# A third of each low half of the attention's running sums goes from VectorE to GpSimd

### What does this kernel compute?

```python
def step(carry, qkv):
    K_sum, KV = carry
    q_t, k_t, v_t = qkv
    K_sum = K_sum + k_t
    KV = KV + k_t[..., :, None] * v_t[..., None, :]
    num = jnp.einsum('bhd,bhde->bhe', q_t, KV)
    den = jnp.maximum(jnp.einsum('bhd,bhd->bh', q_t, K_sum), EPS)
    return ((K_sum, KV), num / den[..., None])
...
h = jax.nn.gelu(jnp.einsum('bsf,efh->bseh', x, W1) + b1)
expert_out = jnp.einsum('bseh,ehf->bsef', h, W2) + b2[None, None]
return jnp.einsum('bsef,bse->bsf', expert_out, selected)
```

### Which lines change?

VectorE subtracts only the first 768 of the 1152 columns of each low half, but for tile 0. The other 384, those of the third bank, are subtracted by GpSimd for tiles 1 to 31: in GpSimd's order behind the gather issued at the slot that goes with tile i-1, once the sums of tile i-1 are done (`cum_ps`), which is when VectorE starts apply i-1. TensorE waits for that part before the third bank of tile i. Those that write `outer` again wait for it too. The semaphores of `deviation` are merged into one for each layer, and its operations are the same.

```diff
+            if b * 2 + r > 2:
+                act.wait_ge(low_third, b * 2 - 2 + r)        # attn_keys
...
+            if b * 2 + r > 2:
+                v.wait_ge(low_third, b * 2 - 2 + r)          # attn_outer
...
-        nc.vector.tensor_tensor(low[n], outer[r], high[n].bitcast(f32), ALU.subtract).then_inc(low_ready, 1)
+        cols = slice(0, HED if b * 2 + r == 0 else THIRD)
+        nc.vector.tensor_tensor(low[n][:, cols], outer[r][:, cols], high[n].bitcast(f32)[:, cols], ALU.subtract
+                                ).then_inc(low_ready, 1)
+
+    def attn_low_third(pool, i):
+        b, r = i // 2, i % 2
+        n = kept(r, b % 2)
+        pool.wait_ge(high_ready, i + 1)
+        if r == 1 and 1 <= b <= B - 2:
+            pool.wait_ge(phi_ready, b + 2)
+        pool.wait_ge(low_ready, i + 1)
+        pool.wait_ge(cum_ps, i)
+        nc.gpsimd.tensor_tensor(low[n][:, THIRD:HED], outer[r][:, THIRD:HED], high[n].bitcast(f32)[:, THIRD:HED],
+                                ALU.subtract).then_inc(low_third, 1)
 
     NBANK, EB = 3, E9 // 3
+    THIRD = 2 * EB * D
...
         for n in range(NBANK):
             cols = slice(n * EB * D, (n + 1) * EB * D)
             o = ps[n][:, 0:EB * D]
+            if n == NBANK - 1 and i >= 1:
+                pe.wait_ge(low_third, i)
...
             for j in range(NS):
                 if j + AHEAD < NS:
                     gather(pool, j + AHEAD)
+                if j in SUMS_AT[0:NT - 1]:
+                    attn_low_third(pool, SUMS_AT.index(j) + 1)
                 for q, at in enumerate(Y_AT):
                     if j == at:
                         gathers_y(pool, q, 1)
```

More of the change, by code:

```diff
@@ L244, in build @@
     zeros_ready = sem("zeros_ready")
-    ln_stats, ln_mv, ve_ready, rstd_part, shift_part, rstd_ready, xn_ready = (
+    ln_stats, ln_mv, deviation_step, rstd_ready, xn_ready = (
         [sem(f"{name}{layer}") for layer in range(2)]
-        for name in ("ln_stats", "ln_mv", "ve_ready", "rstd_part", "shift_part", "rstd_ready", "xn_ready"))
+        for name in ("ln_stats", "ln_mv", "deviation_step", "rstd_ready", "xn_ready"))
     xT_ps, xT_ready = sem("xT_ps"), sem("xT_ready")
@@ L266, in build @@
     y_filled = sem("y_filled")
-    high_ready, low_ready = sem("high_ready"), sem("low_ready")
+    high_ready, low_ready, low_third = sem("high_ready"), sem("low_ready"), sem("low_third")
     outer_ready, cum_ps, cq_ready, sums_ready, y_ready = (
@@ L295, in deviation @@
         pool.wait_ge(ln_mv[layer], g + 1)
-        nc.gpsimd.tensor_tensor(ve[n][:, :], mv[n][:, :, 1], eps4[:, :], ALU.add).then_inc(ve_ready[layer], 1)
-        pool.wait_ge(ve_ready[layer], g + 1)
-        nc.gpsimd.tensor_tensor(rstd[n][:, :], ve[n][:, :], mhalf[:, :], ALU.pow).then_inc(rstd_part[layer], 1)
+        step = 3 * g - (layer == 0 and g > 0)
+        nc.gpsimd.tensor_tensor(ve[n][:, :], mv[n][:, :, 1], eps4[:, :], ALU.add).then_inc(deviation_step[layer], 1)
+        pool.wait_ge(deviation_step[layer], step + 1)
+        nc.gpsimd.tensor_tensor(rstd[n][:, :], ve[n][:, :], mhalf[:, :], ALU.pow).then_inc(deviation_step[layer], 1)
         if layer == 0 and g == 0:
             return
[L301 to L304, removed]
+        pool.wait_ge(deviation_step[layer], step + 2)
+        nc.gpsimd.tensor_tensor(minus[n][:, :], mv[n][:, :, 0], rstd[n][:, :], ALU.mult).then_inc(deviation_step[layer], 1)
+        pool.wait_ge(deviation_step[layer], step + 3)
         nc.gpsimd.tensor_tensor(shift[n][:, :], zero4[:, :], minus[n][:, :], ALU.subtract).then_inc(rstd_ready[layer], 1)
@@ L323, in normalise_first @@
     def normalise_first(v):
-        v.wait_ge(rstd_part[0], 1)
+        v.wait_ge(deviation_step[0], 2)
         for k in range(GT):
```

### What did one profiled run look like?

How to read it: one execution, slowest core, us unless ns; L and a number is a source line. 1 busy time by engine, 2 the same in 40 slices (tenths; PEclk the granted TensorE clock), 3 DMA queues, 4 the chain that set the end, 5 groups by cost and what they waited for, 6 DMA issues and landing times.

```text
span 351.1 us, 8932 instructions
## 1 busy us (share of the span) xinstructions
PE 335.8 (96%) x2441; PEld 299.1 (85%) x2441; DVE 318.8 (91%) x574; ACT 272.4 (78%) x773; POOL 207.4 (59%) x226
## 2 busy tenths in 40 slices
PE   8999968899999999999999999999998999999995
PEld 3888424699999999999999899999997788877875
DVE  5999989999999999998899899998969899988665
ACT  2997956968887888787787788879986878876751
POOL 3799102854334666766767688778777278864110
PEclk9999989999999999999999999999999999999999
DMA  5884497354454554555556654665642002220102
GB/s 158 240 243 104 105 422 255 101 152 135 112 161 135 154 156 150 162 157 155 157 158 157 182 151 128 182 166 153 147 112 69 0 16 54 61 54 30 33 30 62
DMA packets 47120, 47.04 MB, mean 134 GB/s; under 512 B 8528, under 2 KB 35312, under 8 KB 46816
## 3 DMA queue, kind: packets, MB, share of 16 engines
q1 hardware_dynamic: 42032, 37.23, 35.4%
q0 software_dynamic: 4320, 8.86, 10.3%
q10 hardware_dynamic: 720, 0.38, 0.5%
HBM read 32.88 MB, written 13.50 MB: 132 GB/s over the span
## 4 chain that ended last, share of the span: by engine, by line
PE 65%; DVE 15%; POOL 11%; issue 4%; DMA 3%; ACT 1%; ACTq 1%; POOLq 0%; DVEq 0%
PE banks L571 17%; PE banks L582 17%; PE banks L708 7%; PE banks L709 7%; POOL qk_exp L516 3%; POOL rstd L298 3%; PE banks L555 2%; POOL qkv L432 2%; PE banks L790 2%; DVE x_sb L873 2%; DMA qk_exp<-expert_rows,ranki 1%; PE banks L1057 1%; PE banks L331 1%; DVE qkv L925 1%; PE banks L1028 1%
## 5 line engine op out<-in xcount | busy, mean ns | idle before, releaser
L499 POOL DMA_INDIRECT xg<-xn_rows,slot_tok x71 | 76.8, 1081 | 74.8 <-PE banks L555 38.5
L599 ACT ACTIVATE xT<-banks,b1T 128x128 f32<-128x128 f32 x284 | 81.7, 375 | 17.1 <-PE banks L571 16.7
L516 POOL DMA_INDIRECT qk_exp<-expert_rows,ranki x64 | 73.7, 1152 | 19.1 <-issue 18.5
L571 PE MATMUL banks<-xgT,w 128*128 128x128 f32 x568 | 75.4, 276 | 0.1
L582 PE MATMUL banks<-w_sb,xT 128*128 x568 | 75.2, 275 | 0.1
L582 PEld LDWEIGHTS banks<-w_sb,xT 128*128 128x128 f32 x568 | 71.0, 191 | 0.4 <-issue 0.3
L571 PEld LDWEIGHTS banks<-xgT,w 128*128 128x128 f32 x568 | 69.0, 192 | 0.6 <-issue 0.6
L720 DVE TENSOR_TENSOR cq<-banks,phi 128x1152 f32<-128x1152 f32 x32 | 43.2, 1351 | 7.9 <-PE banks L709 7.0
L692 DVE TENSOR_TENSOR low<-outer,high 128x1152 fp32r<-128x1152 f32 x32 | 43.6, 1362 | 1.7 <-ACT high L686 1.7
L729 DVE TENSOR_REDUCE late<-cq 128x144 f32<-128x1152 f32 x32 | 43.0, 1345 | 0.1
L686 ACT CAST high<-outer 128x1152 fp32r<-128x1152 f32 x32 | 37.0, 1157 | 7.0 <-DVE outer L675 5.6
(11 more groups left out here) (216 smaller groups left out, 685.5 us busy)
## 6 DMA issues: line engine op xcount, KB each, us to landing
w<-in_L_ffn_W SPq DMA_DIRECT2D x71, 256.0 KB
expert_rows<-ye SPq DMA_DIRECT2D x71, 64.0 KB
expert_rows<-x_sb SPq DMA_DIRECT2D x2, 2048.0 KB, 10.5
x_sb<-in_L_attn_x SPq DMA_DIRECT2D x8, 256.0 KB, 4.1
xn_rows<-xn_all SPq DMA_DIRECT2D x8, 256.0 KB, 3.2
w_sb<-in_L_ffn_W SPq DMA_DIRECT2D x8, 256.0 KB, 4.3
out<-outer SPq DMA_DIRECT2D x7, 256.0 KB, 2.4
xg<-xn_rows,slot_tok POOLq DMA_INDIRECT x71
```

Source lines behind the costliest of these rows:

```text
L499: pool.indirect_dma_start(out=xg[n][:, :], out_offset=None, in_=xn_dram, in_offset=bass.IndirectOffsetOnAxis(ap=slot_tok[:, j:j + 1], axis ...
L516: pool.indirect_dma_start(out=y_moe[:, i, k, :], out_offset=None, in_=y_dram, in_offset=bass.IndirectOffsetOnAxis(ap=ranki[:, 0, k, i:i + ...
L571: last = nc.tensor.matmul(slot_bank(j)[:, c * P:(c + 1) * P], w1[n][:, c * P:(c + 1) * P], xgT[p][:, :], start=True, stop=True)
L599: last = nc.scalar.activation(hidT[p][:, c, :], slot_bank(j)[:, c * P:(c + 1) * P], ACT.Gelu_apprx_tanh, bias=b1T[:, ds(e * NC + c, 1)])
```

### What were the times without the change?

| | |
|---|---|
| median of 3 runs | 353.87 us (353.07 to 355.08) |
| profiled execution | 352.91 us, span 351.1 us |
| TensorE matmul busy | 335.8 us (96%) |
| VectorE busy | 318.8 us (91%) |
| ScalarE busy | 272.4 us (78%) |
| GpSimd busy | 207.4 us (59%) |
| the 32 attention tiles and 71 slots | about 68 to 264 us of the span |

### Did it help?

New time over old: 1.0319, so slower.

The changed kernel takes 364.4 us, median of 10 runs (363.58 to 366.37), against 353.34 us for the kernel before in the same sets (352.09 to 355.08): a ratio of 1.0319, 95% interval 1.0293 to 1.0345, so 11.1 us slower. The forecast was slower, 359.5 us in a range of 352.5 to 366 us.

The account below looks back on a forecast made before the run. The prediction took TensorE to set the pace and GpSimd to have no room: 20 us more work over 9.7 us of slack is 10.7 us, less 5 us of gather leeway, so 353.9 + 5.7 = 359.5 us, range 352.5 to 366 us.

Parts of the forecast that it names:

- TensorE sets the pace of the stage, and VectorE's relief is worth almost nothing.: Tile stage: TensorE busy 23.66 of 24 us; VectorE loses 14 us of work, off the path, worth at most 1.5 us.
- GpSimd has no room, and this is the main cause.: In 24 us of the stage, GpSimd's 18.96 us busy plus 0.30 us issue per operation make 24.4 us, the whole stretch.
- The sum, 20 us of new work less 9.7 us of slack.: GpSimd, 116 to 253 us: some 24 subtractions at 0.85 us, 20 us over 9.7 us of slack, 10.7 us too much.
- A gather may come 5 us late before TensorE waits.: Gathers, issued three slots ahead, may come about 5 us late before their transposes wait, leaving 5.7 us of loss.
- A subtraction that falls behind collides with VectorE.: A late GpSimd subtraction, no longer under apply, can collide with VectorE's outer products; nothing added for it beyond the range.
- The other side.: GpSimd's issue gaps and stretched gathers shrink, it keeps pace, TensorE's 1.5 us idle ends: 352.4 us; chance of faster 0.17.

Follow-up runs that it names:

- 192 columns: Changed kernel, but GpSimd subtracts 192 columns of each tile instead of 384 and VectorE 960 instead of 768: 354.69, 355.87, 360.52 and 361.74 us.

### Why the direction was right and the loss twice as large

**TensorE sets the pace of the stage, and VectorE's relief is worth almost nothing.** Right. The forecast said that 14 us off VectorE would leave the end where it was; a subtraction of 768 columns takes 0.96 us instead of 1.36, so the relief is 0.40 us and not 0.45 for each of 31 tiles, 12 us. With the third of the low halves left out altogether from tile 3 on, so that no engine did it, the kernel took 352.3 us against 353.02, a ratio of 0.9981 (0.9959 to 1.0002). VectorE's wait for the running sums grew from 7.0 to 18.2 us instead.

**GpSimd has no room, and this is the main cause.** Right, and shown by the load. Its 31 subtractions of 1.03 us come on top of a queue in which each gather takes 0.95 us or more with 0.30 us of issue ahead. With half of the expert gathers left out, 32 fewer instructions on GpSimd, the changed kernel took 350.84 us instead of 364.4, while the kernel before with the same left out took 351.56: all of the 3.2% hangs on GpSimd's load. With the subtraction on GpSimd for tiles 1 to 7 only, ahead of the expert gathers, the time was 353.29 us, ratio 1.0003. TensorE's direct wait for the third, 8.1 us in the changed kernel, is only where the lateness comes out: with GpSimd subtracting into a spare tile for which TensorE does not wait, and VectorE subtracting all columns, the kernel took 365.11 us. TensorE then stood still for 10.4 us ahead of other work, 4.4 us of it behind late tokens and late layer norm steps of GpSimd and 5.2 us behind instructions of VectorE that the subtraction had stretched.

**The sum, 20 us of new work less 9.7 us of slack.** About right, with two slips. From 116 to 264 us the trace shows 21 subtractions of 1.04 us, where the forecast counted 24 tiles (21 running sums start between 116 and 253 us in the kernel before); each with 0.02 and 0.16 us of issue around it in the place of 0.30 adds 0.92 us where 0.85 was taken, 19.3 us in all instead of 20.4. From the first gather of expert results to the last gather of tokens the changed kernel needs 146.19 us against 136.27, 9.9 us more, where 10.7 was forecast. (353.9 and 5.7 are 359.6, not 359.5 us.)

**The start of the crowded stretch.** The forecast has no term for it. TensorE is on time up to tile 10, but GpSimd is not: in the tiles without expert gathers GpSimd waits for the running sums and for phi (the keys and queries that VectorE prepares) ahead of the subtraction, up to 2.2 us each time. That is free there, but the first expert gather starts at 119.24 us instead of 116.11, so the crowded part begins 3.1 us late. With the 9.9 us the last gather of tokens starts 13.05 us late:

```profile
252.38 0.95 POOL L499 DMA_INDIRECT xg<-xn_rows,slot_tok  x1 [0.30 <-PE banks L555]
259.38 0.27 PE L555 MATMUL banks<-cst,xg 128*128 128x128 f32 x1
260.95 0.34 PE L708 MATMUL banks<-high,tri_r 128*128 128x384 f32 x1
```
(before; the changed kernel:)
```profile
265.43 0.95 POOL L499 DMA_INDIRECT xg<-xn_rows,slot_tok  x1 [0.30 <-issue]
271.03 0.27 PE L555 MATMUL banks<-cst,xg 128*128 128x128 f32 x1
272.60 0.34 PE L730 MATMUL banks<-high,tri_r 128*128 128x384 f32 x1
```

**A gather may come 5 us late before TensorE waits.** Wrong, and with the late start this is what made 5.7 us out of 11. The last gather of tokens is 13.05 us late and TensorE's last running sums 11.65 us: only 1.4 us were absorbed. Two things were wrong in it.

The size, for the gathers: the forecast gave no more for the 5 us than that a gather is issued three slots ahead. Before, the last gather started 7.0 us ahead of its transpose. Where late tokens were really waited for, in the run with the spare tile, the last three transposes came 3.8, 4.1 and 4.75 us after the start of their gathers (in the last the gather itself was stretched to 1.88 us). The leeway was 2.2 to 3.2 us. The last of them:

```profile
267.81 1.88 POOL L499 DMA_INDIRECT xg<-xn_rows,slot_tok  x1 [0.30 <-issue]
272.56 0.33 PE L555 MATMUL banks<-cst,xg 128*128 128x128 f32 x1 [0.74 <-DMA xg<-xn_rows,slot_tok]
```

And the object: what TensorE waited for in the changed kernel was never a late gather but the third of the low half, for which the forecast has no leeway at all. The description of the kernel says that a low half is made nearly two tiles ahead of its sum; the trace shows much less. Before, the last one was ready at 257.33 us and its sums started at 260.95, 3.6 us later; on GpSimd the third stands behind a gather and behind the sums of the tile before. With half the expert gathers left out, where GpSimd keeps pace, the third of tile 30 is ready at 253.22 us, 2.2 us before its bank starts, and nothing waits; in the changed kernel it is ready at 267.40 and TensorE has waited 1.18 us for it:

```profile
252.22 1.00 POOL L711 TENSOR_TENSOR low<-outer,high 128x384 fp32r<-128x384 f32 x1
255.38 0.34 PE L731 MATMUL banks<-high,tri_r 128*128 128x384 f32 x1
```
(half the gathers left out; the changed kernel:)
```profile
266.39 1.01 POOL L710 TENSOR_TENSOR low<-outer,high 128x384 fp32r<-128x384 f32 x1
267.45 0.44 PE L730 MATMUL banks<-high,tri_r 128*128 128x384 f32 x1 [1.18 <-POOL low L710]
```

With the measured 1.40 us in the place of the 5, 9.92 in the place of 10.7 and 3.13 us of late start, the forecast's sum gives the 11.65 us that were lost. This shows how the loss is made up and is no test of it, as the 1.40 is itself the difference between the two latenesses.

**A subtraction that falls behind collides with VectorE.** The mechanism was named and no price put on it. Where its subtraction falls under the multiplication by the queries, which reads PSUM, that multiplication took 1.35 us, the same as without it. Elsewhere it meets instructions of VectorE with both inputs in SBUF:

```profile
123.99 0.94 POOL L499 DMA_INDIRECT xg<-xn_rows,slot_tok  x1 [0.30 <-issue]
124.62 2.43 DVE L679 TENSOR_TENSOR outer<-phi,qkv 128x1024 f32<-128x1024 f32 x1
124.95 1.01 POOL L710 TENSOR_TENSOR low<-outer,high 128x384 fp32r<-128x384 f32 x1
126.12 1.77 POOL L516 DMA_INDIRECT qk_exp<-expert_rows,ranki  x1 [0.16 <-issue]
```

The outer product takes 2.43 us instead of 1.21, the subtraction its usual 1.01. Over the kernel this stretched the outer products by 5.2 us and the subtractions of VectorE by 3.8 us (34.9 against 31 times 0.958 and one of 1.36), and two multiplications that take 0.42 us took 1.70 us, 2.6 us more in all. So 11.6 of the 12.4 us that VectorE was to gain were given back. The Trainium skill, page "SBUF — State Buffer", section "Who interferes with whom", says that a VectorE instruction with two SBUF inputs contends with a GpSimd instruction that reads SBUF, and that the loser is blocked for the whole instruction. The trace fits both, as the outer product ends 1.09 us after the subtraction does, nearly a whole outer product later. What the collisions cost in time is not settled. With half the expert gathers left out the outer products were stretched by 6.3 us, VectorE's subtractions by nothing, and the kernel was not slower; where GpSimd subtracted into the spare tile, one of them, 1.2 us long, stood in front of 2.91 us of TensorE's idle time. They cost where nothing else has slack, and how much of the 11 us is theirs was not measured apart. No run took the collisions away and kept GpSimd's load.

**The other side.** That GpSimd keeps pace and TensorE's idle time shrinks, 352.4 us, did not happen with 384 columns. The reordering saved the gathers nothing: token and expert gathers took 1.09 and 1.17 us on average from 116 to 264 us, against 1.03 and 1.20 before, over both 1.12 against 1.11.

### What carries over to other kernels?

An engine that is 59% busy over the span can be full in the stage where work is to be moved to it: add the issue gap of each instruction to its busy time there, and count its true waits as the only room. Then ask of everything that stands behind the new work in that engine's order, and of the new work's own result, how long before its use it is ready now; the shortest of these times is the leeway, and here it was 2 us where 5 were assumed. And ask first what the engine to be relieved is waiting for; here it waited for TensorE, so leaving the work out altogether gained 0.2%.

### What was not expected of the hardware?

- The recorded starts do not say who waits. In the changed kernel a subtraction of GpSimd that starts 0.02 us behind a gather took its usual time, and an instruction of VectorE recorded as started 0.33 us before it was the one that waited (124.62 and 124.95 us above; likewise 220.66 and 221.26). In the run with the spare tile even a multiplication of VectorE that takes 0.42 us alone, and would have been over before the subtraction's recorded start, took 1.82 us:

```profile
151.03 0.95 POOL L499 DMA_INDIRECT xg<-xn_rows,slot_tok  x1 [0.31 <-issue]
151.47 1.82 DVE L765 SCALAR_TENSOR_TENSOR late<-rden,late 128x256 f32<-128x256 f32 x1
152.00 1.00 POOL L712 TENSOR_TENSOR spare<-outer,high 128x384 bf16<-128x384 f32 x1
```

  It is no rule that GpSimd wins. With 192 columns an outer product recorded from 132.12 us took 1.36 us, and the subtraction recorded from 132.41, as close behind its gather, took 1.51 instead of 0.60.
- The gathers are held up by VectorE too. The gather at 126.12 us took 1.77 us and ended 0.84 us after the outer product did (127.05 us); free of it a gather takes 0.95 us. In the kernel before, 28 gathers between 60 and 260 us took over 1.25 us; each started during an instruction of VectorE with two SBUF inputs and ended 0.81 to 0.83 us after it.
- Moving 384 columns cost GpSimd 1.03 us for each tile and saved VectorE 0.40 us: two and a half times as much, and in the queue that had no room.
